# Down products of the last three chunks tile by tile, each tile in a PSUM bank of its own, with its own norm, addition and store

## What was changed

The four tiles' sums get a bank each, 4, 2, 5 and 3. The first products use banks 0 to 3 for chunks 0 to 3 and from then on banks 0 and 1 alone, with waits to match. Down products of chunks 0 to 7 go as before. Those of chunks 8, 9 and 10 go tile by tile: the three chunks of tile 0, then of tile 1, and so on. The final norm goes in three groups, tiles 0 and 1, tile 2, and tile 3; the negated mean moves from VectorE to ScalarE, and each tile has its own addition and its own store (four of 128 KB in place of two of 256 KB).

```diff
--- before.py
+++ after.py
...
+BY_TILE = 3
+
+ENDS = ((0, 1), (2,), (3,))
...
+        def pre_bank(c):
+            return c if c < 4 else c % 2
+
+        def end_of(per_tile):
+
+            if len(per_tile.shape) == 3:
+                return per_tile.rearrange("p s t -> p (s t)")
+            return per_tile.rearrange("p s t c -> p (s t) c")
+
+        def sum_of_tile(t):
+            return ps[:, (O0, 2, O1, 3)[t], 0:D]
...
-            for p in range(2):
-                sp.wait_ge(S["end_added"], p + 1)
-                sp.dma_start(out[p * PT:(p + 1) * PT].rearrange("t p c -> p t c"), x[:, p * PT:(p + 1) * PT, :]) \
-                    .then_inc(S["out_stored"], 16)
-            sp.wait_ge(S["out_stored"], 16 * 2)
+            for t in range(GT):
+                sp.wait_ge(S["end_added"], t + 1)
+                sp.dma_start(out[t], x[:, t, :]).then_inc(S["out_stored"], 16)
+            sp.wait_ge(S["out_stored"], 16 * GT)
...
+            def pre_wait(c):
+
+                pe.wait_ge(S["e_silu"], c - 3 if c < 6 else c - 1)
+
             def expert_pre(c, w=slice(0, GW), done=True):
                 cols = slice(c * P, (c + 1) * P)
-                last = product(ps[:, c % 4, w], [(w1h[:, k, cols], w1l[:, k, cols], xh[0][:, k, w], xl[0][:, k, w])
+                last = product(ps[:, pre_bank(c), w], [(w1h[:, k, cols], w1l[:, k, cols], xh[0][:, k, w], xl[0][:, k, w])
...
+            def down_product(c, t):
+                tk = slice(t * P, (t + 1) * P)
+                return product(sum_of_tile(t), [(hh[c % SLOTS][:, tk], hl[c % SLOTS][:, tk], w2h[:, c, :], w2l[:, c, :])],
+                               start=False, stop=c == MC - 1, group_check=False)
+
+            def expert_bias(t):
+                tk = slice(t * P, (t + 1) * P)
+                pe.matmul(sum_of_tile(t), combT[:, tk], b2l[:], start=True, stop=False, skip_group_check=True)
+                pe.matmul(sum_of_tile(t), combT[:, tk], b2h[:], start=False, stop=False, skip_group_check=True)
+
             def expert_down(c):
                 pe.wait_ge(S["e_hi"], c + 1)
                 pe.wait_ge(S["e_lo"], c + 1)
+                if c == 0:
+                    pe.wait_ge(S["u_added"], UC + 2)
+                    pe.wait_ge(S["e_silu"], 4)
                 for t in range(GT):
-                    tk = slice(t * P, (t + 1) * P)
-                    dst = tiles_of(O0 + t // PT)[:, t % PT, :]
-                    if c == 0 and t == 0:
-                        pe.wait_ge(S["u_added"], UC + 2)
                     if c == 0:
-                        pe.matmul(dst, combT[:, tk], b2l[:], start=t % PT == 0, stop=False, skip_group_check=True)
-                        pe.matmul(dst, combT[:, tk], b2h[:], start=False, stop=False, skip_group_check=True)
-                    last = product(dst, [(hh[c % SLOTS][:, tk], hl[c % SLOTS][:, tk], w2h[:, c, :], w2l[:, c, :])],
-                                   start=False, stop=c == MC - 1, group_check=False)
-                    if c == MC - 1 and t % PT == PT - 1:
-                        last.then_inc(S["e_down"], 1)
-                if c < MC - 1:
-                    last.then_inc(S["e_down"], 1)
+                        expert_bias(t)
+                    last = down_product(c, t)
+                last.then_inc(S["e_down"], 1)
+
+            def last_downs():
+
+                for t in range(GT):
+                    for c in range(MC - BY_TILE, MC):
+                        if t == 0:
+                            pe.wait_ge(S["e_hi"], c + 1)
+                            pe.wait_ge(S["e_lo"], c + 1)
+                        last = down_product(c, t)
+                    last.then_inc(S["e_tile"], 1)
...
-                    pe.wait_ge(S["e_silu"], c + RUN_AHEAD - 3)
+                    pre_wait(c + RUN_AHEAD)
                     expert_pre(c + RUN_AHEAD)
-                expert_down(c)
+                if c < MC - BY_TILE:
+                    expert_down(c)
+            last_downs()
...
-                act.activation(hidd[:, c, :], ps[:, c % 4, :], ACT.Silu, bias=b1s[:, c:c + 1]).then_inc(S["e_silu"], 1)
+                act.activation(hidd[:, c, :], ps[:, pre_bank(c), :], ACT.Silu, bias=b1s[:, c:c + 1]).then_inc(S["e_silu"], 1)
...
-                act.wait_ge(S["end_mean"], p + 1)
-                for t in range(PT):
-                    last = act.activation(yacc[:, p, t], update_source(UD + p)[:, t, :], ACT.Identity,
-                                          bias=ushift[:, p, t:t + 1])
-                last.then_inc(S["end_centred"], 1)
+            act.wait_ge(S["u_off"], 6)
+            for n, tiles in enumerate(ENDS):
+                some = slice(tiles[0], tiles[-1] + 1)
+                act.wait_ge(S["end_mv"], n + 1)
+                act.activation(end_of(ushift)[:, some], end_of(umv)[:, some, 0], ACT.Copy, scale=-1.0) \
+                    .then_inc(S["end_mean"], 1)
+                act.wait_ge(S["end_mean"], n + 1)
+                for t in tiles:
+                    act.activation(end_of(yacc)[:, t], sum_of_tile(t), ACT.Identity, bias=end_of(ushift)[:, t:t + 1]) \
+                        .then_inc(S["end_centred"], 1)
...
-            def end_stats(p, t):
-                dve.wait_ge(S["e_down"], MC + p)
-                ins = dve.bn_stats(ustats[:, p, t, :], update_source(UD + p)[:, t, :])
-                if t == PT - 1:
-                    ins.then_inc(S["u_stats"], 1)
-
-            def end_aggregate(p):
-                dve.wait_ge(S["u_stats"], UD + p + 1)
-                dve.wait_ge(S["u_shift"], UD + p - 1)
-                for t in range(PT):
-                    last = dve.bn_aggr(umv[:, p, t, :], ustats[:, p, t, :])
-                last.then_inc(S["u_mv"], 1)
-
-            def end_mean(p):
-                dve.wait_ge(S["u_mv"], UD + p + 1)
-                dve.tensor_scalar(ushift[:, p], umv[:, p, :, 0], -1.0, None, ALU.mult).then_inc(S["end_mean"], 1)
-
-            end_stats(0, 0)
-            end_stats(0, 1)
+            def end_stats(t):
+                dve.wait_ge(S["e_tile"], t + 1)
+                dve.bn_stats(end_of(ustats)[:, t, :], sum_of_tile(t)).then_inc(S["end_stats"], 1)
+
+            def end_aggregate(n):
+                dve.wait_ge(S["end_stats"], ENDS[n][-1] + 1)
+                for t in ENDS[n]:
+                    last = dve.bn_aggr(end_of(umv)[:, t, :], end_of(ustats)[:, t, :])
+                last.then_inc(S["end_mv"], 1)
+
+            def end_add(n, t):
+                dve.wait_ge(S["end_rstd"], n + 1)
+                dve.wait_ge(S["end_centred"], t + 1)
+                xt = x[:, t, :]
+                dve.scalar_tensor_tensor(xt, end_of(yacc)[:, t], end_of(urstd)[:, t:t + 1], xt, ALU.mult, ALU.add) \
+                    .then_inc(S["end_added"], 1)
+
+            dve.wait_ge(S["u_shift"], UD)
+            dve.wait_ge(S["x_shifted"], 2)
+            end_stats(0)
+            end_stats(1)
             end_aggregate(0)
-            end_stats(1, 0)
-            end_mean(0)
-            end_stats(1, 1)
+            end_stats(2)
             end_aggregate(1)
-            end_mean(1)
-            for p in range(2):
-                dve.wait_ge(S["x_shifted"], p + 1)
-                dve.wait_ge(S["u_rstd"], UD + p + 1)
-                dve.wait_ge(S["end_centred"], p + 1)
-                for t in range(PT):
-                    xt = x[:, p * PT + t, :]
-                    last = dve.scalar_tensor_tensor(xt, yacc[:, p, t], urstd[:, p, t:t + 1], xt, ALU.mult, ALU.add)
-                last.then_inc(S["end_added"], 1)
+            end_add(0, 0)
+            end_stats(3)
+            end_aggregate(2)
+            end_add(0, 1)
+            end_add(1, 2)
+            end_add(2, 3)
...
-            update_rstd(UD)
-            update_rstd(UD + 1)
+            pool.wait_ge(S["u_added"], UD)
+            for n, tiles in enumerate(ENDS):
+                some = slice(tiles[0], tiles[-1] + 1)
+                pool.wait_ge(S["end_mv"], n + 1)
+                pool.tensor_scalar(end_of(uvar)[:, some], end_of(umv)[:, some, 1], EPS, None, ALU.add) \
+                    .then_inc(S["end_var"], 1)
+                pool.wait_ge(S["end_var"], n + 1)
+                pool.tensor_tensor(end_of(urstd)[:, some], end_of(uvar)[:, some], neghalf[:, 0:len(tiles)], ALU.pow) \
+                    .then_inc(S["end_rstd"], 1)
```

More of the change, by code:

```diff
@@ L239, in build_program @@
                  "f_stats f_mv f_var f_rstd f_xn f_turned f_hi f_lo "
-                 "u_turned u_stats u_mv u_var u_rstd u_shift u_off u_added x_shifted end_mean end_centred end_added "
+                 "u_turned u_stats u_mv u_var u_rstd u_shift u_off u_added x_shifted end_stats end_mv end_var end_rstd end_mean end_centred end_added "
                  "proj k_copied k_done v_done q_done dq_pack dq_f dq_code dq_w dq_hi dq_lo dq_lo_v col_tot col_rn col_rnkq col_c scaled scaled_act "
@@ L250, in build_program @@
                  "sel_clear comb_clear r_comb_hi r_chain r_gap r_second r_comb r_turned r_copied "
```

(4 more changed lines are left out.)

## What the kernel has to compute

```python
def _layernorm(x, axis=-1, eps=1e-05):
    m = jnp.mean(x, axis=axis, keepdims=True)
    v = jnp.var(x, axis=axis, keepdims=True)
    return (x - m) / jnp.sqrt(v + eps)
...
    scores = xf @ gate_w.T + gate_b + bias
    top_scores, top_idx = jax.lax.top_k(scores, TOP_K)
    gates = jax.nn.softmax(top_scores, axis=-1)
    comb = jnp.sum(jax.nn.one_hot(top_idx, E, dtype=gates.dtype) * gates[..., None], axis=1)
    h = jax.nn.silu(jnp.einsum('td,ehd->teh', xf, w1) + b1)
    y = jnp.einsum('teh,edh->ted', h, w2) + b2
    out = jnp.einsum('ted,te->td', y, comb)
...
    x = x + _layernorm(_L1_ffn_ref(_layernorm(x, axis=-1), ...), axis=-1)
```

## Baseline

| what | value |
|---|---|
| median of three runs | 271.02 us (270.91 to 271.99) |
| profiled execution | 271.97 us, span of its slowest core 270.2 us |
| spans of the eight cores | 267.9 to 270.2 us |
| TensorE matmul busy | 252.6 us, 93% |
| VectorE busy | 180.9 us, 67% |
| ScalarE busy | 122.2 us, 45% |
| GpSimd busy | 98.1 us, 36% |
| TensorE's share of the chain that ended last | 76% |

### Profiler output for the unedited kernel

One profiled execution on the slowest core, in us unless ns is written; L12 is line 12 of the kernel. 1 busy time (PEld: TensorE's weight loads), 2 busy tenths in 40 slices (PEclk: granted clock), 3 DMA queues, 4 the chain that ended last, 5 costly groups with the idle time before them and its releaser, 6 DMA issues.

```text
span 270.2 us, 4049 instructions; the slowest of 8 cores (267.9 to 270.2 us)
## 1 busy us (share of the span) xinstructions
PE 252.6 (93%) x1441; PEld 213.3 (79%) x1441; DVE 180.9 (67%) x404; ACT 122.2 (45%) x214; POOL 98.1 (36%) x136
## 2 busy tenths in 40 slices
PE   6899897999999999999979999999999797999990
PEld 4788457888888888888868888898788365989990
DVE  3699886988989864427884533379744976563645
ACT  1497833465455434332512427453335521463412
POOL 2158457776776850006570005404200345100002
PEclk9799999999999999999999999999999999999997
DMA  6944300232230013000000085000000000000002
GB/s 144 246 128 120 116 0 2 61 115 90 89 94 23 2 44 150 2 0 0 2 0 0 1 236 209 1 2 0 0 2 0 0 0 1 4 0 2 0 0 78
DMA packets 8323, 13.29 MB, mean 49 GB/s; under 512 B 1360, under 2 KB 7392, under 8 KB 8048
## 3 DMA queue, kind: packets, MB, share of 16 engines
q1 hardware_dynamic: 8304, 13.05, 16.2%
HBM read 12.52 MB, written 0.52 MB: 48 GB/s over the span
## 4 chain that ended last, share of the span: by engine, by line
PE 76%; DVE 10%; issue 4%; ACT 4%; POOL 2%; DMA 2%; DVEq 0%; SPq 0%; POOLq 0%; ACTq 0%
PE ps L335 23%; PE ps L337 22%; PE ps L336 22%; PE ps L351 3%; PE ps L345 2%; DMA x<-x_in 2%; DVE xn L900 2%; DVE xl L908 1%; PE ps L596 1%; ACT qT L738 1%; PE ps L490 1%; DVE ps L985 1%; POOL frstd L1323 1%; ACT xh L670 1%; DVE hsum L1167 1%
## 5 line engine op out<-in xcount | busy, mean ns | idle before, releaser
L335 PE MATMUL ps<-xl,wfh 128*128 128x512 f32 (+1 forms) x136 | 52.6, 387 | 2.9 <-DVE hid L1058 1.5
L337 PE MATMUL ps<-xh,wfl 128*128 128x512 f32 (+1 forms) x136 | 52.0, 382 | 0.0
L336 PE MATMUL ps<-xh,wfh 128*128 128x512 f32 (+1 forms) x136 | 51.8, 381 | 0.0
L757 ACT ACTIVATE hh<-hid 128x512 fp32r<-128x512 f32 x32 | 20.2, 632 | 49.3 <-DVE hid L1058 49.3
L1064 DVE TENSOR_TENSOR hl<-hid,hh 128x512 fp32r<-128x512 f32 x32 | 29.8, 930 | 15.4 <-ACT hh L757 15.4
L335 PE MATMUL ps<-wfl,hh 128*128 128x256 f32 x128 | 36.2, 283 | 0.0
L336 PE MATMUL ps<-wfh,hh 128*128 128x256 f32 x128 | 36.2, 283 | 0.0
L337 PE MATMUL ps<-wfh,hl 128*128 128x256 f32 x128 | 36.2, 283 | 0.0
L1378 POOL TENSOR_TENSOR weight<-code,sc 128x384 f32<-128x384 fp8e4 x32 | 32.1, 1024 | 8.9 <-DVE code L960 8.9
L1058 DVE TENSOR_TENSOR hid<-hid,ps 128x512 f32<-128x512 f32 x32 | 21.7, 678 | 19.9 <-PE ps L337 12.6
L335 PEld LDWEIGHTS ps<-xl,wfh 128*128 128x128 f32 x136 | 25.7, 189 | 7.5 <-DVE hid L1058 1.7
(11 more groups left out here) (190 smaller groups left out, 552.0 us busy)
## 6 DMA issues: line engine op xcount, KB each, us to landing
pk<-packed SPq DMA_DIRECT2D x16, 192.0 KB, 2.5
sc<-scales SPq DMA_DIRECT2D x16, 192.0 KB
w1raw<-w SPq DMA_DIRECT2D x1, 1408.0 KB, 8.4
w2raw<-w SPq DMA_DIRECT2D x1, 1408.0 KB, 12.4
x<-x_in SPq DMA_DIRECT2D x4, 256.0 KB, 5.9
wcraw<-wl SPq DMA_DIRECT2D x1, 1024.0 KB, 6.4
waraw<-wqkv SPq DMA_DIRECT2D x3, 256.0 KB, 6.2
out<-x SPq DMA_DIRECT2D x2, 256.0 KB, 2.2
```

What stands on the lines that cost most here:

```text
L335: pe.matmul(dst, ah, bl, start=start and k == 0, stop=False, skip_group_check=not group_check)
L336: pe.matmul(dst, ah, bh, start=False, stop=False, skip_group_check=not group_check)
L337: last = pe.matmul(dst, al, bh, start=False, stop=stop and k == n - 1, skip_group_check=not group_check)
L757: act.activation(hh[n % SLOTS][:], hid[par][:], ACT.Copy).then_inc(S["hid_hi"], 1)
```

## Measured

The kernel needs nearly the same time, 0.48% less.

The changed kernel takes 269.95 us in the median, the kernel before 271.27 us on the same chip (20 runs each). The ratio is 0.9952, 95% interval 0.9936 to 0.9968: 1.3 us less, between 0.9 and 1.7. The profiled execution took 269.62 us, its cores' spans are 266.7 to 267.8 us (267.9 to 270.2 before). In some executions pairs of cores ran at a lower granted clock (0.81 to 0.98 in place of 0.99 to 1.00) and took up to 26 us longer, in four of the experiments in most executions, so the ratios leave the slowest of these out and the means of spans are over cores at 0.99 or more.

The account below looks back on a forecast made before the run. TensorE was taken to set the pace up to the last expert product, with a serial tail behind. Saving 0.8 us by the last addition and 0.3 in the store gave 271.02 - 1.1 = 269.9 us, range 269.3 to 270.7.

Parts of the forecast that it names:

- TensorE's work stays: Expert products at the end: the same 36 products are done, only tile by tile, so TensorE's work is unchanged.
- the narrower ring of two banks: First expert products: two banks should cost nothing, since each bank has long been read when it is wanted.
- A pause of about 0.25 us in TensorE ahead of tile 0's product of chunk 10: Chunk 10 is wanted at 260.31 us, its low part ready at 260.51; TensorE stalls about 0.25 us.
- One tile's chain of statistics, power and addition behind the last product: Tail after the last product: one tile remains, last addition ends at about 266.7 us, not 267.52; 0.8 us saved.
- A store of half the size saves 0.3 us: End of the kernel: the last store is 128 KB in place of 256 KB, estimated 0.3 us less.
- The feared other side: Later operands of chunks 9 and 10 and four queued store issues cost over 1 us more than saved: 271.4 us.

Follow-up runs that it names:

- the pause filled: The changed kernel with tile 1's chunk 8 product put ahead of tile 0's chunk 10; mean span 1.33 us under that of the kernel before.

## Review

### Why the prediction was right

The prediction was 269.9 us, a saving of 1.1 us or 0.4%; measured were 269.95 us and 1.3 us less than before (ratio 0.9952, interval 0.9936 to 0.9968). The main cause is that one tile in place of two is left for norm, addition and store when the last down product ends. The end of the last addition moved from 3.74 to 2.85 us behind the start of the last matmul, the end of the span behind it from 2.88 us (mean of eight cores) to 2.14 us, and TensorE pays a pause of 0.43 us: 0.89 + 0.74 - 0.43 = 1.2 us. With norm, addition and store put back to pairs, the products still going tile by tile, cores at a granted clock of 0.99 or more were only 0.22 us faster than before, against 1.26 us for the whole change run again.

**TensorE's work stays, and the narrower ring of two banks costs nothing: right.** The first matmul of the fifth expert product and that of chunk 8 lie 259.59 - 234.42 = 25.17 us apart before and 258.22 - 233.05 = 25.17 us after, on the slowest core of each; over all cores it is 25.15 to 25.18 us both times. Before and after the change, the fifth product starts at:

```profile
234.42 0.39 PE L335 MATMUL ps<-xl,w1h 128*128 128x512 f32 x1
```

```profile
233.05 0.39 PE L349 MATMUL ps<-xl,w1h 128*128 128x512 f32 x1
```

**A pause of about 0.25 us in TensorE ahead of tile 0's product of chunk 10: right in place, too small.** It was worked out as the end of VectorE's pair of subtractions minus the moment when the product was wanted (0.20 us here). It measured 0.43 us: 0.15 us more pass from the end of the subtraction to the matmul's start, and the second matmul comes 0.08 us late.

**One tile's chain of statistics, power and addition behind the last product, 0.8 us saved net of the pause: too large.** The chain saved 0.89 us and 0.46 us net of the pause. The interval from the start of the last statistics to the end of the power was taken as 1.80 us and measured 1.85 us. But the statistics were to start 0.04 us behind the last matmul's end and started 0.21 us behind it (263.32 against 263.11): the addition of tile 0 still had VectorE, from 262.92 to 263.40 us. Where the tiles end further apart, 1.2 us on cores at a granted clock of 0.95 to 0.97 (seen with the stores alone put back, and with the pause filled), the distance to the last addition was 2.71 or 2.72 us in place of 2.85. The last addition itself took 0.48 us, not 0.43. Of the 0.89 us, 0.46 came from statistics of the third tile and additions of the first two out of the way earlier, and 0.43 from one addition in place of two: with everything behind the products in pairs the distance was 3.28 us, with the stores alone in pairs 2.85 us.

**A store of half the size saves 0.3 us: too small.** It was estimated from one landing time, 2.2 us for 256 KB on one core. On the eight cores the span ended 2.60 to 3.34 us behind the last addition with the store of 256 KB and 2.12 to 2.16 us with that of 128 KB. With two stores of 256 KB put back and nothing else, the end came 2.58 to 3.05 us behind the last addition, and the mean span was 0.58 us under that of before in place of 1.26. The last packet ended 1.94 us behind the last addition before (mean of eight cores) and 1.39 us after, so 0.55 us are bytes moved sooner. The other 0.19 us are the wait from the last packet to the landing: 0.34 to 0.99 us with 256 KB, 0.33 to 0.35 us with 128 KB. For a transfer issued by GpSimd the Trainium skill, "DMA: Bandwidth & Descriptors", section "Anatomy of one DMA — SWDGE (gpsimd) path", gives 2.0 us and the bytes over 436 GB/s, most of the fixed part being the wait for the write's receipt. These stores come from SyncE's queue. The slope would make the difference 0.3 us, an estimate by that page, and the measured one is 0.7 us; the last store of 128 KB landed 1.7 us after its issue, under the page's fixed part, and only 0.34 us of that lies behind the last packet. So the measurement decides.

The two last misses point opposite ways, -0.3 and +0.4 us, and leave the sum at 1.1 us against 1.2. That the total came out is luck: no term but the unchanged work of TensorE was right in size. The sum also starts from 271.02 us, the kernel before in three runs; its median in twenty is 271.27 us, and from there a saving of 1.1 us gives 270.2 us. The feared other side, a queue of four store issues and operands coming later on the slowest core, didn't happen: the pause is 0.35 or 0.36 us, up to the first matmul, on all eight cores, and the last store is issued 0.03 us behind the last addition on each.

### What to carry to other kernels

- In a serial tail count what is left behind the last product, and reorder the last products so that only the smallest piece is: earlier statistics and additions, one addition in place of two, and a smaller store were worth 0.46, 0.43 and 0.7 us here. With the order of the products alone, the rest in pairs, the kernel was 0.22 us faster than before; with the finer norm, additions and stores and only the last chunk by tile, 0.05 us, within the error.
- Let the pieces finish about as far apart as the slowest engine behind them takes for one. Here GpSimd takes about 1.0 us for a norm group; with tiles 0.36, 0.72 and 1.08 us apart the last addition ended 4.36, 3.57 and 2.85 us behind the last matmul's start. Where the gain stops wasn't tried: at 1.08 us the last statistics still waited about 0.2 us, and at 1.2 us, on cores at a lower granted clock, the distance was 2.71 us. A queue worked in order, with an addition that waits ahead of statistics that are ready, passes the delay on.
- Size the last store by all cores, not by the landing time of one.
- For reading a sum while the next is written, each tile had a PSUM bank of its own. The Trainium skill, "PSUM — Partial Sum Buffer", section "Terms", says that two engines in one bank and quadrant (32 partitions) at once are an error. No run here shows it, as every kernel kept them apart.

### What the runs showed of the hardware

Stores of 256 KB land at different times, by core, in the same execution of the kernel before: the medians of the eight cores are 2.2 to 2.8 us. The view of the store's line on core 1 and on core 2:

```profile
DMA to landing us min/median/max: 2.2/2.2/2.2
```

```profile
DMA to landing us min/median/max: 2.6/2.7/2.9
```

The four of 128 KB on core 0 of the changed kernel:

```profile
DMA to landing us min/median/max: 1.7/1.9/2.0
```

The last of the four is the quickest, 1.7 us on every core of that execution; run again it took 1.7 to 2.0 us. What decides the time that a core gets wasn't tried.

GpSimd's addition of a constant to one element of each partition took 0.22 or 0.23 us, but 0.37 us where VectorE's additions of two SBUF operands ran beside it, and the power behind it began as much later. The two on core 0 of the changed kernel, and VectorE's two additions beside the second:

```profile
262.86 0.23 POOL L1500 TENSOR_SCALAR uvar<-umv 128x1 f32<-128x1 f32 x1
...
263.88 0.86 DVE L1331 SCALAR_TENSOR_TENSOR x<-yacc,urstd,x 128x256 f32<-128x256 f32 x2
...
264.05 0.37 POOL L1500 TENSOR_SCALAR uvar<-umv 128x1 f32<-128x1 f32 x1 [0.22 <-DVE umv L1324]
```

The Trainium skill, "SBUF — State Buffer", section "SBUF: two separate sides", has a port pair that a VectorE instruction with two inputs in SBUF and a GpSimd instruction take by turns. The trace agrees in part: the slow one ends at 264.42 us, 0.11 us behind the first of VectorE's additions, with 0.15 us lost; but the power that starts at 264.51 us took its usual 0.66 us though VectorE's second addition ran until 264.74. No experiment here separates the two engines. A norm group's power took 0.65 or 0.66 us for one element of each partition and 0.71 us for two (0.81 us beside VectorE's additions in the kernel with everything behind the products in pairs): splitting groups finer hardly makes each shorter on GpSimd.
